# Key projection of a cross-attention block: the first context chunk by column halves, its rounding on VectorE

**Profile.** The page is one execution under the profiler, slowest core; times in us unless marked ns, Lnnn a source line. Parts: engine busy times, 40 slices in busy tenths (PEclk is TensorE's granted clock), DMA queues, the critical chain, the costliest instruction groups (busy, mean ns, idle before and its releaser), DMA issues.

```text
span 125.7 us, 3111 instructions; the slowest of 8 cores (124.3 to 125.7 us)
## 1 busy us (share of the span) xinstructions
PE 117.9 (94%) x1155; PEld 98.1 (78%) x1155; DVE 85.0 (68%) x277; ACT 74.6 (59%) x173; POOL 49.2 (39%) x76
## 2 busy tenths in 40 slices
PE   6959999999989999999999997999998999999990
PEld 6948999996779888788787765877686886886790
DVE  0017872889885767466485888898988665678751
ACT  0735276897096386585867599397887876132300
POOL 3000147369934998089505995000000001676000
PEclk9999999999999999999999999999999999999999
DMA  3999999920197001800081000000000000000022
GB/s 88 203 253 285 288 254 239 291 52 0 33 289 228 3 0 37 297 5 0 0 286 53 0 5 3 5 0 0 5 0 0 0 5 3 10 0 0 0 73 73
DMA packets 7009, 10.57 MB, mean 84 GB/s; under 512 B 1297, under 2 KB 3314, under 8 KB 6994
## 3 DMA queue, kind: packets, MB, share of 16 engines
q1 hardware_dynamic: 6274, 9.22, 26.5%
q10 hardware_dynamic: 720, 1.15, 3.9%
HBM read 9.92 MB, written 0.46 MB: 83 GB/s over the span
## 4 chain that ended last, share of the span: by engine, by line
PE 80%; DMA 6%; issue 5%; DVE 3%; ACT 3%; ACTq 0%; DVEq 0%
PE prob_ps L1100 16%; PE side_ps L1037 10%; PE score_ps L1085 9%; PE out_ps L1117 7%; PE score_ps L1017 6%; DMA ctx_flat<-in_ctx_t 6%; PE out_ps L1037 5%; PE prob_ps L1017 4%; PE score_ps L1142 3%; PE out_ps L1169 2%; PE out_ps L963 2%; PE side_ps L1169 2%; PE score_ps L1194 2%; PE side_ps L1194 2%; ACT scores L462 2%
## 5 line engine op out<-in xcount | busy, mean ns | idle before, releaser
L462 ACT ACTIVATE scores<-scores,neg_max 112x750 f32<-112x750 f32 x32 | 29.3, 917 | 7.6 <-DVE neg_max L676 7.6
L1100 PEld LDWEIGHTS prob_ps<-ident,scores 112*125 112x125 f32 x192 | 25.1, 188 | 6.6 <-issue 3.4
L1100 PE MATMUL prob_ps<-ident,scores 112*125 112x112 f32 x192 | 28.2, 279 | 1.8 <-ACT scores L462 0.9
L676 DVE CUSTOM_DVE_ANT_0 scores<-score_ps,bias_sb,half_max 112x374 f32<-112x374 f32 x32 | 18.2, 603 | 4.2 <-PE score_ps L1085 4.2
L676 DVE CUSTOM_DVE_ANT_0 scores<-score_ps,bias_sb 112x376 f32<-112x376 f32 x32 | 16.4, 544 | 3.5 <-PE score_ps L1085 3.5
L715 DVE COPY probs<-prob_ps 125x336 f32<-125x336 f32 x20 | 10.1, 505 | 7.0 <-PE prob_ps L1100 6.9
L339 POOL TENSOR_SCALAR v<-squares_sum 112x1 f32<-112x1 f32 x2 | 0.4, 192 | 29.9 <-ACT bo_row L594 29.9
L474 ACT ACTIVATE probs<-prob_ps 125x336 f32<-125x336 f32 x20 | 8.9, 445 | 3.4 <-PE prob_ps L1100 3.3
L329 POOL TENSOR_TENSOR w_lo<-w_flat,w_hi 128x512 fp32r<-128x512 f32 x8 | 10.3, 1287 | 0.7
L862 DVE TENSOR_TENSOR ctx_lo<-ctx_flat,ctx_hi 128x750 fp32r<-128x750 f32 x4 | 3.7, 936 | 7.8 <-ACT ctx_hi L512 7.8
L327 POOL TENSOR_SCALAR w_hi<-w_flat 128x512 fp32r<-128x512 f32 x8 | 5.0, 621 | 9.6 <-DMA w_flat<-in_fa_t 6.0
(11 more groups left out here) (220 smaller groups left out, 299.8 us busy)
## 6 DMA issues: line engine op xcount, KB each, us to landing
w_flat<-in_w_in_t SPq DMA_DIRECT2D x8, 256.0 KB, 12.9
w_flat<-in_w_in_t SPq DMA_DIRECT2D x2, 512.0 KB, 14.0
w_flat<-in_w_out_t SPq DMA_DIRECT2D x1, 1024.0 KB, 7.8
w_flat<-in_fb_t SPq DMA_DIRECT2D x1, 1024.0 KB, 6.2
w_flat<-in_fa_t SPq DMA_DIRECT2D x1, 1024.0 KB, 5.8
x_in<-in_x SPq DMA_DIRECT2D x2, 448.0 KB, 8.9
bias_sb<-in_bias SPq DMA_DIRECT2D x2, 328.1 KB, 14.1
ctx_flat<-in_ctx_t ACTq DMA_DIRECT2D x3, 188.0 KB, 6.2
```

The lines of the kernel that those rows point to most:

```text
L462: nc.scalar.activation(scores[:, w % NSC, :], scores[:, w % NSC, :], ACT.Exp, bias=neg_max[:, w:w + 1], scale=-1.0, accum_out=sums[:, w:w ...
L676: nc.vector.tensor_tensor_reduce(out=scores[:, w % NSC, cols], in0=score_bank[h][0:TW, 0:SH[f]], in1=bias_sb[:, QUARTERS[q][1], cols], sca ...
L1100: last = nc.tensor.transpose(prob_ps[j][0:SW, s * TW:(s + 1) * TW], scores[:, w % NSC, (BT * j + s) * SW:(BT * j + s + 1) * SW], ident[0:T ...
```

**Old kernel.**

| | us |
|---|---|
| time, median of 3 runs (lowest to highest) | 127.32 (127.01 to 127.56) |
| profiled execution, its own time | 127.46 |
| its span, slowest core (core 4) | 125.7 |
| spans of cores 0 to 3 | 124.5, 124.5, 125.2, 124.3 |
| spans of cores 4 to 7 | 125.7, 124.3, 125.2, 124.3 |
| TensorE busy, core 4 | 117.9 (94%) |
| VectorE, ScalarE, GpSimd busy | 85.0, 74.6, 49.2 |

**Task.**

```python
# per core: x (224 x 512), ctx (750 x 512); 16 heads of 32
q = layernorm(x) @ w_q.T + b_q
k = ctx @ w_k.T + b_k
v = ctx @ w_v.T + b_v
scores = (q * SCALING) @ k.T (per head) + attn_bias   # masked keys: NEG_INF
x = x + (softmax(scores) @ v) @ out_proj_w.T + out_proj_b
# then layernorm(x) through a 32-prototype FFN: the two nearest prototypes of a row,
# each with a rank-16 pair A, B and a bias, weighted by softmax(-distance / temp)
x = x + ffn(layernorm(x))
```

**Change tried.** ScalarE no longer rounds chunk 0: VectorE copies each half to its high part and subtracts for the low part at once. TensorE runs all three passes over the first half of chunk 0, then all three over the second. ScalarE rounds the high weights of chunks 0 and 1 one after the other, then chunk 1's context in halves, each after its own load; the low parts of chunk 1 are by halves too. Chunks 2 and 3 and the loads are as before.

```diff
 ScalarE
             high_wk(0)
+            high_wk(1)
             for f in range(2):
-                high_ctx(0, f, slice(SO[f], SO[f] + SH[f]))
-            high_wk(1)
-            high_ctx(1, 2, slice(0, S))
-            high_ctx(2, 3, slice(0, S))
+                high_ctx(1, ctx_half_loaded[1][f], 1, slice(SO[f], SO[f] + SH[f]))
+            high_ctx(2, ctx_loaded[2], 1, slice(0, S))
             high_wk(2)
             high_wk(3)
-            high_ctx(3, 4, slice(0, S))
+            high_ctx(3, ctx_loaded[3], 2, slice(0, S))
 VectorE
+            def first_high_ctx(f):
+                part = slice(SO[f], SO[f] + SH[f])
+                eng.wait_ge(ctx_half_loaded[0][f], 16)
+                nc.vector.tensor_copy(ctx_hi[:, 0, part], ctx_raw[:, 0, part]).then_inc(first_ctx_hi_ready, 1)
...
-            for k in range(2):
-                low_ctx(k)
-                low_wk(k)
+            first_high_ctx(0)
+            low_ctx(0, first_ctx_hi_ready, 1, halves[0])
+            low_wk(0)
+            first_high_ctx(1)
+            low_ctx(0, first_ctx_hi_ready, 2, halves[1])
+            for f in range(2):
+                low_ctx(1, ctx_hi_ready, f + 1, halves[f])
+            low_wk(1)
 TensorE
+            def first_chunk():
+                for f in range(2):
+                    if f:
+                        keep_warm(WARM_HALF)
+                    for n, (a, c) in enumerate(PASSES):
+                        if n == 0:
+                            eng.wait_ge(wk_hi_ready, 1)
+                            eng.wait_ge(first_ctx_hi_ready, f + 1)
+                        if n == 1:
+                            eng.wait_ge(ctx_ready, f + 1)
+                        if n == 2:
+                            eng.wait_ge(wk_ready, 1)
+                        for g in range(K_TILES // 2):
+                            key_pass(2 * g + f, g, f, 0, a, c, start=(n == 0), stop=False)
+
+            def second_chunk():
+                for n, (a, c) in enumerate(PASSES):
+                    for f in range(2):
+                        if n == 0:
+                            eng.wait_ge(wk_hi_ready, 2)
+                            eng.wait_ge(ctx_hi_ready, f + 1)
+                        if n == 1:
+                            eng.wait_ge(ctx_ready, f + 3)
+                        if n == 2:
+                            eng.wait_ge(wk_ready, 2)
+                        for g in range(K_TILES // 2):
+                            key_pass(2 * g + f, g, f, 1, a, c, start=False, stop=False)
...
-            for k in range(KT - 1):
-                first_keys(k)
+            first_chunk()
+            second_chunk()
+            third_chunk()
             last_keys(0, 5)
```

More of the change, by code:

```diff
@@ L220, in build @@
         wk_loaded = [sem(f"wk_loaded{k}") for k in range(KT)]
-        ctx_loaded = [sem(f"ctx_loaded{n}") for n in range(KT + 1)]
+        ctx_half_loaded = [[sem(f"ctx{k}_{f}_loaded") for f in range(2)] for k in range(2)]
+        ctx_loaded = {k: sem(f"ctx{k}_loaded") for k in range(2, KT)}
         wq_loaded = [sem(f"wq_loaded{i}") for i in range(2)]
@@ L228, in build @@
         wk_hi_ready, wk_ready = sem("wk_hi_ready"), sem("wk_ready")
-        ctx_hi_ready, ctx_ready = sem("ctx_hi_ready"), sem("ctx_ready")
+        first_ctx_hi_ready, ctx_hi_ready, ctx_ready = sem("first_ctx_hi_ready"), sem("ctx_hi_ready"), sem("ctx_ready")
         wq_hi_ready, wq_ready = sem("wq_hi_ready"), sem("wq_ready")
@@ L282, in _ @@
                 if k in SHARED_CHUNKS:
-                    eng.dma_start(ctx_raw[:, k, SH[0]:S], ctx_t[k * P:(k + 1) * P, SH[0]:S]).then_inc(ctx_loaded[k + 1], 16)
+                    eng.dma_start(ctx_raw[:, k, SH[0]:S], ctx_t[k * P:(k + 1) * P, SH[0]:S])\
+                       .then_inc(ctx_half_loaded[1][1] if k == 1 else ctx_loaded[k], 16)
             eng.dma_start(bias_col[:, :], b_in).then_inc(bias_col_loaded, 16)
@@ L501, in _ @@
                 part = slice(SO[f], SO[f] + SH[f])
[L502 to L505, removed]
+                eng.dma_start(ctx_raw[:, 0, part], ctx_t[0:P, part]).then_inc(ctx_half_loaded[0][f], 16)
+            eng.dma_start(ctx_raw[:, 1, 0:SH[0]], ctx_t[P:2 * P, 0:SH[0]]).then_inc(ctx_half_loaded[1][0], 16)
+            eng.dma_start(ctx_raw[:, 2, :], ctx_t[2 * P:3 * P, :]).then_inc(ctx_loaded[2], 16)
+            eng.dma_start(ctx_raw[:, 3, 0:SH[0]], ctx_t[3 * P:4 * P, 0:SH[0]]).then_inc(ctx_loaded[3], 16)
             def high_wk(k):
@@ L508, in high_wk, with high_ctx @@
                 nc.scalar.activation(w_hi[KEY][:, k, :], w_raw[KEY][:, k, :], ACT.Copy).then_inc(wk_hi_ready, 1)
-            def high_ctx(k, n, part):
-                eng.wait_ge(ctx_loaded[n], 32 if k in SHARED_CHUNKS else 16)
+            def high_ctx(k, loaded, transfers, part):
+                eng.wait_ge(loaded, 16 * transfers)
                 nc.scalar.activation(ctx_hi[:, k, part], ctx_raw[:, k, part], ACT.Copy).then_inc(ctx_hi_ready, 1)
             high_wk(0)
+            high_wk(1)
             for f in range(2):
-                high_ctx(0, f, slice(SO[f], SO[f] + SH[f]))
-            high_wk(1)
-            high_ctx(1, 2, slice(0, S))
-            high_ctx(2, 3, slice(0, S))
+                high_ctx(1, ctx_half_loaded[1][f], 1, slice(SO[f], SO[f] + SH[f]))
+            high_ctx(2, ctx_loaded[2], 1, slice(0, S))
             high_wk(2)
             high_wk(3)
-            high_ctx(3, 4, slice(0, S))
+            high_ctx(3, ctx_loaded[3], 2, slice(0, S))
             def high_wq(i):
@@ L858, in low_wk, with low_ctx @@
                                         w_hi[KEY][:, k, :].bitcast(F32), ALU.subtract).then_inc(wk_ready, 1)
-            def low_ctx(k):
-                eng.wait_ge(ctx_hi_ready, k + 2)
-                nc.vector.tensor_tensor(ctx_lo[:, k, :], ctx_raw[:, k, :], ctx_hi[:, k, :].bitcast(F32),
-                                        ALU.subtract).then_inc(ctx_ready, 1)
-            for k in range(2):
-                low_ctx(k)
-                low_wk(k)
+            def first_high_ctx(f):
+                part = slice(SO[f], SO[f] + SH[f])
+                eng.wait_ge(ctx_half_loaded[0][f], 16)
+                nc.vector.tensor_copy(ctx_hi[:, 0, part], ctx_raw[:, 0, part]).then_inc(first_ctx_hi_ready, 1)
+            def low_ctx(k, high_ready, count, part):
+                eng.wait_ge(high_ready, count)
+                nc.vector.tensor_tensor(ctx_lo[:, k, part], ctx_raw[:, k, part], ctx_hi[:, k, part].bitcast(F32),
+                                        ALU.subtract).then_inc(ctx_ready, 1)
+            halves = [slice(SO[f], SO[f] + SH[f]) for f in range(2)]
+            first_high_ctx(0)
[6 more added lines that the diff above has]
+            low_wk(1)
             eng.wait_ge(x_loaded, 16)
@@ L872, in _ @@
             nc.vector.tensor_scalar(veps[:, :], mv[:, :, 1], EPS, None, ALU.add).then_inc(veps_ready, 1)
-            low_ctx(2)
+            low_ctx(2, ctx_hi_ready, 3, slice(0, S))
             low_wk(2)
             refine_root()
-            low_ctx(3)
+            low_ctx(3, ctx_hi_ready, 4, slice(0, S))
             eng.wait_ge(bias_col_loaded, 16)
@@ L984, in key_pass_waits, with third_chunk @@
                     eng.wait_ge(wk_hi_ready, k + 1)
-                    if k:
-                        eng.wait_ge(ctx_hi_ready, k + 2)
+                    eng.wait_ge(ctx_hi_ready, k + 1)
                 if n == 1:
-                    eng.wait_ge(ctx_ready, k + 1)
+                    eng.wait_ge(ctx_ready, k + 3)
                 if n == 2:
                     eng.wait_ge(wk_ready, k + 1)
-            def first_keys(k):
+            def third_chunk():
                 for n, (a, c) in enumerate(PASSES):
[L995 to L1002, removed]
+                    key_pass_waits(2, n)
+                    for j in range(K_TILES):
+                        g, f = divmod(j, 2)
+                        key_pass(j, g, f, 2, a, c, start=False, stop=False)
             def last_keys(j0, j1):
```

**Predicted.** TensorE waits for loads in chunk 0, then the chain from x holds chunk 3; core 4 gains about 1.2 us, core 2 nothing, so 127.32 less 0.55 is 126.77 us, range 126.1 to 127.3 us.

**Effect.** The kernel now needs 0.78% less time.

| | before | after |
|---|---|---|
| time, median of 20 runs each (lowest to highest), us | 127.21 (126.5 to 128.09) | 126.30 (125.45 to 127.65) |
| ratio after to before, 95% interval | | 0.9922 (0.9895 to 0.9948) |
| profiled execution, its own time, us | 127.46 | 126.47 |
| spans of cores 0 to 3 in it | 124.5, 124.5, 125.2, 124.3 | 124.2, 123.1, 123.5, 124.7 |
| spans of cores 4 to 7 in it | 125.7, 124.3, 125.2, 124.3 | 123.9, 123.4, 124.1, 123.1 |

What follows compares the result with a forecast made beforehand.

Steps and rivals of the forecast that it cites:

- the change fills TensorE's idle time ahead of the second half of chunk 0: TensorE, chunk 0: two passes move into the wait; chunks 0 to 2 end about 1.5 us earlier on core 4.
- the wait behind the first pass goes too: TensorE, chunk 0: the 0.25 us between first and second pass disappears, counted in the about 1.5 us on core 4.
- chunk 3 is held by the chain from x through statistics, root and shift to the low weights: Chunk 3's first matmul needs low weights, done at 19.5 us on core 4, limiting that core's gain to about 1.2 us.
- core 2 gains nothing and stays at 125.2 us: Core 2, start of chunk 3: already waiting for low weights, ends still at 125.2 us; slowest core gains 0.5 us.
- within 0.5%: Whole kernel's time: change within 0.5% of before, chance 0.52, against 0.44 for faster and 0.04 for slower.
- the slowest core has 104.8 us behind chunk 3's start: TensorE after chunk 3's start: full to the end, 104.8 us left on core 4, ending at 124.5 us.
- the kernel gets slower if VectorE's new work delays the statistics or chunk 1: VectorE's copies and halved subtractions delay them; slowest core starts chunk 3 about 0.6 us later, 127.9 us; slower chance 0.04.

**Why the prediction held for the time, and which step missed.**

The time is that of the slowest of eight cores. The mean span over all cores and runs of a kernel swings less, and the figures below go by it: 124.40 us before, 123.51 us after.

The main cause of the measured 0.91 us: two passes of chunk 0's first half now run while the second half is still being loaded and rounded. With this order alone, put into the kernel before, the mean span fell by 0.69 us. VectorE's copies (0.36 us a half) in place of ScalarE's (0.50 us, the first one queued behind the weights), with chunk 1 rounded by halves, gave 0.45 us by themselves, also by the mean span; the sum is more than 0.89 us, so one takes up part of what the other would bring, in the same idle time or at the second bound. Chunk 3 of the key projection therefore starts earlier, at 19.2 to 20.1 us instead of 20.2 to 21.0 us in the two profiled executions (part of it because x landed late in the one before, as told below), and about 104 us of full TensorE work follow unchanged. The gain stops at a second bound, the chain from x's landing to chunk 3's low parts.

- That the change fills TensorE's idle time ahead of the second half of chunk 0: right in kind. With TensorE's order alone, and ScalarE still rounding, the mean span fell by 0.69 of 0.89 us (124.40 to 123.71 us). With the order undone and all else kept, 0.44 of the 0.89 us were lost again (123.95 us). The size was read from core 4, which had the longest of these idle times: 1.44 us, where the eight cores averaged 0.6 us. TensorE's own work ahead of chunk 3 became 2.3 us shorter on that core (1.5 us forecast) and 0.9 us shorter on average.
- That the wait behind the first pass goes too, worth 0.25 us: right in kind, too small for what stands in its place. All of the change but the new order gave 0.45 us by the mean span; it was not measured how this divides between VectorE's copies and chunk 1's halves.
- That chunk 3 is held by the chain from x through statistics, root and shift to the low weights, which the change leaves alone: right. Three more small steps in that chain, about 0.6 us, left the kernel before as it was (mean span 124.77 us against 124.92 us, on another chip). The kernel after lost about 0.6 us by them on the four cores that ran at full clock (124.17 us against 123.55 us, the latter on the first chip; the kernel before had 124.44 and 124.39 us on the two chips), and its lead over the kernel before on that chip was 0.53 us over all cores. In the trace after, the chain of waits of the slowest core begins with the load of x and passes none of chunks 0 to 2.
- That core 2 gains nothing and stays at 125.2 us, so that the slowest core gains 0.5 us: this step missed. Core 2 ended at 123.5 us. The chain's length is fixed, 6.8 us from x's landing to chunk 3, but not its start: on core 2 x needed 11.8 us from issue to landing before and 10.5 us after. In the eight cores of the profiled execution before it was 10.7 to 11.8 us, on average 11.2 us; the kernel after and the kernels of the six experiments issue the same loads in the same order and show 10.0 to 11.6 us, with averages of 10.5 to 10.7 us. It is not the change that makes x land earlier: in the kernel before with nothing but the longer chain, which begins with x's landing, the average is 10.5 us too. One execution with a late x was read as the floor, and the forecast gain of 0.55 us became 0.91 us. The 126.30 us lie within the range of 126.1 to 127.3 us, but "within 0.5%" was named as the likeliest outcome, and the measured change is 0.8%. That the range held owes something to its width, as x was 0.6 us later on average in the execution that the forecast was read from.
- That the slowest core has 104.8 us behind chunk 3's start: right for that core, but not a fixed tail. 0.8 us of it was one collision of VectorE and GpSimd near 76 us, which comes to another core in another execution (core 3 after, 0.65 us).
- That the kernel gets slower if VectorE's new work delays the statistics or chunk 1: it did not happen. On core 1 VectorE finished chunk 1's low weights at 10.5 us and then had no more to do until x landed at 12.35 us.

**What to carry to other kernels.**

When one wait is filled, look for the next thing that the same instruction waits for, and measure how far behind it stands: a small delay put into that other chain, before and after the change, shows it more surely than one trace does. A bound that begins with a DMA's landing must be read from all cores and more than one execution, as the landing moves by more than the gain that is argued about. Time in which an engine waits for another is not free for more work if that work holds the other engine up. Where the time is the slowest of many cores, the mean span over cores and runs told effects of 0.4 us apart (standard errors of 0.04 to 0.07 us) that the times themselves left open.

**What the runs showed of the hardware.**

VectorE and GpSimd hold each other up. On the slowest cores of both traces a VectorE subtraction of attention rows runs beside a GpSimd subtraction near 75 us. Core 4 before:

```profile
75.97 1.26 POOL L426 TENSOR_TENSOR ctx_hi<-w_flat,ctx_hi 32x512 fp32r<-32x512 f32 x1
...
76.33 1.15 DVE L738 SCALAR_TENSOR_TENSOR xt_lo<-attn,bias_col,xt_hi 128x224 fp32r<-128x224 f32 x1
```

TensorE idles for 0.80 us behind it. Core 3 after:

```profile
75.02 1.26 POOL L428 TENSOR_TENSOR ctx_hi<-w_flat,ctx_hi 32x512 fp32r<-32x512 f32 x1
...
75.16 1.38 DVE L740 SCALAR_TENSOR_TENSOR xt_lo<-attn,bias_col,xt_hi 128x224 fp32r<-128x224 f32 x1
...
77.57 0.88 PE L1138 MATMUL prob_ps<-ident,scores 112*125 112x112 f32 x6 [0.65 <-DVE probs L717]
```

Core 1 after, where GpSimd is at rest at that moment:

```profile
74.28 0.45 DVE L740 SCALAR_TENSOR_TENSOR xt_lo<-attn,bias_col,xt_hi 128x224 fp32r<-128x224 f32 x1
```

The same instruction takes 1.38 us or 0.45 us, and TensorE waits 0.65 us for what follows. Who starts second pays: on these two cores VectorE's ends 0.25 us after GpSimd's; on core 4 after, where VectorE's begins at 75.04 us and GpSimd's at 75.09 us, VectorE's takes its 0.45 us and GpSimd's 1.53 us. With chunk 3's low weights moved ahead of the root, GpSimd's root took 2.46 us for 1.86 us, and in every trace it ends 0.55 to 0.58 us after VectorE's last subtraction. The Trainium skill, "SBUF — State Buffer", section "SBUF: two separate sides", says that the two engines share a pair of ports under an exclusive lock, which a VectorE operation with two SBUF inputs and a GpSimd operation that reads SBUF cannot hold together. By that rule the slowed ones should be such pairs, and the trace agrees: both subtractions read two SBUF inputs.

The load of x, 448 KB issued at 2.1 to 2.2 us on every core, landed 10.0 to 11.8 us later over 64 cores in eight traces.

A late first weight can cost a core some 2 us. In one execution (the new order alone in the kernel before) TensorE of core 3 idled for 1.79 us up to 7.48 us; its granted clock, 1.0 until 8 us, was 0.68 in 8 to 10 us, 0.50 in 10 to 12 us and 0.97 in 12 to 14 us, although TensorE was busy all that time. It started chunk 3 at 22.1 us, 2.2 us after its low weights were ready (19.9 us); the other seven cores started it at 19.0 to 20.6 us. The clock stayed at 1.0 on core 4 of the kernel before, which idled for 1.44 us up to 8.82 us.
